# Hot-feature ids in rows of 128 with two unused columns behind each

### What is the reference?

```python
e = jnp.stack([tbl_0[ids[:, 0]], ..., tbl_25[ids[:, 25]]], axis=1)
sd = jnp.einsum('bfd,bd->bf', e, dense)
ss = jnp.einsum('bfd,bgd->bfg', e, e)
iu, ju = jnp.triu_indices(26, k=1)
z = jnp.concatenate([dense, sd, ss[:, iu, ju]], axis=1)
h = jnp.concatenate([z, dense], axis=1)
h = jnp.maximum(h @ W_top1 + b_top1, 0.0)
h = jnp.maximum(h @ W_top2 + b_top2, 0.0)
y = h @ W_top3
```

### What does the change do?

The fp16 ids of a tile stand in six rows of 130 columns, of which 128 are used, where they stood in 768 columns without gaps. ScalarE writes them so, and VectorE's comparison reads three such rows; its destination is the same memory as before.

```diff
-        hot_ids16 = [sb(f"hot_ids16_{u}", [K, HOT * P], fp16) for u in range(2)]
+        hot_ids16 = [sb(f"hot_ids16_{u}", [K, HOT * (P + 2)], fp16) for u in range(2)]
...
-                at = sum(len(group) for group in HOT_GROUPS[:g]) * P
+                at = sum(len(group) for group in HOT_GROUPS[:g])
+                found = hot_ids16[u][:, :].rearrange("k (s b) -> k s b", s=HOT)[:, :, 0:P]
...
-                    made = dve.tensor_scalar(onehot[g][:, to:to + n * P],
-                                             hot_ids16[u][:, at + lo * P:at + (lo + n) * P],
+                    made = dve.tensor_scalar(onehot[g][:, to:to + n * P].rearrange("k (s b) -> k s b", s=n),
+                                             found[:, at + lo:at + lo + n],
                                              row_of32[0:K, c:c + 1], None, ALU.is_equal)
...
-                copy(hot_ids16[u][:, :], hot_ids[u][0:K, :]).then_inc(hot_ids16_ready, 1)
+                copy(hot_ids16[u][:, :].rearrange("k (s b) -> k s b", s=HOT)[:, :, 0:P],
+                     hot_ids[u][0:K, :].rearrange("k (s b) -> k s b", s=HOT)).then_inc(hot_ids16_ready, 1)
```

### What did one profiled run look like?

One profiled execution on the slowest core, in us unless ns is written; L12 is line 12 of the kernel. 1 busy time (PEld: TensorE's weight loads), 2 busy tenths in 40 slices (PEclk: granted clock), 3 DMA queues, 4 the chain that ended last, 5 costly groups with the idle time before them and its releaser, 6 DMA issues.

```text
span 437.6 us, 11157 instructions
## 1 busy us (share of the span) xinstructions
PE 378.8 (87%) x4450; PEld 372.6 (85%) x4450; DVE 229.6 (52%) x572; ACT 178.5 (41%) x322; POOL 311.1 (71%) x331
## 2 busy tenths in 40 slices
PE   0076889989989898989899898989899898988597
PEld 0065888989989898989899898989899898988596
DVE  5566534765463727465564727374655636344052
ACT  3453341444353444344452534354443434346051
POOL 5877777777777777777777777777777777777210
PEclk9998899999999999999999999999999999999889
DMA  7994221323323232323223142323223231222100
GB/s 191 284 275 102 76 72 51 93 67 81 80 53 108 53 101 56 101 59 91 66 54 106 49 107 53 98 59 98 62 73 84 54 106 49 71 57 66 31 10 10
DMA packets 29510, 36.74 MB, mean 84 GB/s; under 512 B 8983, under 2 KB 21589, under 8 KB 29364
## 3 DMA queue, kind: packets, MB, share of 16 engines
q0 software_dynamic: 10368, 21.03, 18.4%
q1 hardware_dynamic: 17108, 9.95, 9.2%
q10 hardware_dynamic: 2016, 5.51, 4.0%
HBM read 33.37 MB, written 0.01 MB: 76 GB/s over the span
## 4 chain that ended last, share of the span: by engine, by line
PE 40%; POOL 38%; issue 16%; DMA 2%; DVE 2%; ACT 0%; POOLq 0%; DVEq 0%
POOL rows L314 38%; PE tp L634 16%; PE gp L664 12%; PE h1p L676 4%; PE tp L645 3%; DMA rows<-in_tbl,idx 2%; PE h2p L686 2%; PE h1p L674 1%; DVE feats L344 1%; PE gp L785 1%; DVE onehot L383 0%; ACT feats L515 0%; DVE w1z L390 0%; PE gp L776 0%; PE h1p L686 0%
## 5 line engine op out<-in xcount | busy, mean ns | idle before, releaser
L314 POOL DMA_INDIRECT rows<-in_tbl,idx x320 | 308.0, 963 | 99.3 <-issue 96.0
L664 PE MATMUL gp<-feats 128*123 128x104 f32 x1024 | 122.9, 278 | 21.2 <-ACT feats L515 8.6
L634 PE MATMUL tp<-onehot,table_part 125*128 125x128 bf16 x2304 | 135.0, 222 | 7.0 <-issue 6.1
L634 PEld LDWEIGHTS tp<-onehot,table_part 125*128 125x128 bf16 x2304 | 133.6, 100 | 7.8 <-issue 7.8
L664 PEld LDWEIGHTS gp<-feats 128*123 128x123 f32 x1024 | 118.0, 194 | 24.3 <-issue 24.3
L515 ACT ACTIVATE dots<-gp 27x208 f32<-27x208 f32 x128 | 79.3, 620 | 86.9 <-PE gp L664 86.2
L515 ACT ACTIVATE feats<-tp 128x256 f32<-128x256 f32 (+2 forms) x87 | 56.5, 722 | 141.8 <-PE tp L634 75.1
L344 DVE COPY feats<-tp 128x256 f32<-128x256 f32 (+2 forms) x89 | 54.8, 671 | 113.2 <-PE tp L634 69.5
L335 DVE COPY dots<-gp 27x208 f32<-27x208 f32 x128 | 77.3, 604 | 62.1 <-PE gp L664 61.2
L645 PE MATMUL tp<-ident,rows 128*128 128x128 f32 x320 | 49.3, 277 | 26.4 <-DMA rows<-in_tbl,idx 24.3
L383 DVE TENSOR_SCALAR onehot<-hot_ids,row_of 125x384 bf16<-125x384 f16 x256 | 66.0, 321 | 4.7 <-ACT hot_ids L515 4.7
(11 more groups left out here) (35 smaller groups left out, 65.1 us busy)
## 6 DMA issues: line engine op xcount, KB each, us to landing
hot_ids<-in_hot_ids ACTq DMA_DIRECT2D x14, 384.0 KB
rows<-in_tbl,idx POOLq DMA_INDIRECT x320
dots<-in_tbl SPq DMA_DIRECT2D x6, 448.0 KB
dense<-in_dense_by_tile SPq DMA_DIRECT2D x1, 1024.0 KB, 12.7
hot_ids<-in_hot_ids SPq DMA_DIRECT2D x2, 384.0 KB
z<-dots SPq DMA_DIRECT2D x16, 39.0 KB
w<-in_W_top SPq DMA_DIRECT2D x1, 512.0 KB
z<-dots SPq DMA_DIRECT2D x16, 30.0 KB
```

Of the source, the lines that this page charges most:

```text
L314: pool.indirect_dma_start(rows[u][:, row_at[f] * D:(row_at[f] + 1) * D], None, io[f"tbl_{f - 1}"][:, :], bass.IndirectOffsetOnAxis(idx[u][ ...
L634: last = pe.matmul(tp[b][:, s * P:(s + 1) * P], part[:, rows_at:rows_at + D], onehot[g][:, hots:hots + P], start=c == 0 and i == 0, stop=c ...
L664: last = pe.matmul(gp[h % 2][0:P - PAD + NF, c * P:c * P + PER * (NF - 1)], feats[u][:, b * PAD:(b + PER - 1) * PAD + NF], batch[:, b:b + ...
```

### How long did it take before?

| | before |
|---|---|
| median of 3 runs (lowest to highest) | 440.27 us (440.04 to 442.52) |
| the profiled execution's own time | 439.46 us |
| its span | 437.6 us |
| TensorE matmul busy | 378.8 us, 87% |
| VectorE busy | 229.6 us, 52% |
| ScalarE busy | 178.5 us, 41% |
| GpSimd busy | 311.1 us, 71% |

### Faster or slower?

The edit cost 1.5% of the run time.

The changed kernel took 447.05 us (median of 4 executions, 446.64 to 451.41), beside 441.39 us for the kernel before in the same comparison: a ratio of 1.0147, 95% interval 1.0084 to 1.0211. It is slower. The execution that the profile shows is the slowest of the four, 451.41 us with a span of 449.6; its TensorE had a mean granted clock of 0.966, the others 0.973, the profiled one of before 0.984.

What follows compares the result with a forecast made beforehand. It took GpSimd's gathers and TensorE's work as nearly level chains. TensorE grows by 10 us, less 3.4 of slack, less about 1 for overlaps: 440.3 + 5.6, near 445 us, range 437.5 to 449.

Steps and rivals of the forecast that it cites:

- its own sum, 440.3 + 5.6: Whole kernel: 440.3 us before, plus TensorE's 10 us growth less 3.4 slack and about 1 for overlaps.
- two chains nearly level: Per tile: GpSimd's gathers take about 25 us, TensorE about 24.2; TensorE starts behind and catches up only in the last.
- The slack: Last tile: TensorE waits 3.4 us for gathered rows, so it can lose about that before it alone sets the end.
- The rate of a comparison: VectorE's 256 one-hot comparisons: gaps in the source halve the column rate, estimated at 0.1 us more each.
- 12 comparisons delay the copy: Every second tile: 12 comparisons ahead of the copy add 1.2 us, in six such tiles 7 us.
- The 0.8 ns a column: VectorE's rate outside the fast form, from two 256-column copies in 0.81 us and two 128-column operations in 0.61 us.
- The first two tiles: Start of the kernel: the second tile, where 32 comparisons are crowded, adds about 3 us.
- The other side: Comparisons slow by 0.03 us or less, slack hides it, gathers are disturbed less; end 3 us earlier, about 437 us.

### Why was the prediction right, and in which sizes it missed?

The prediction said slower, 445 us (its own sum, 440.3 + 5.6, gives 445.9), in a range of 437.5 to 449. The kernel took 447.05 us beside 441.39 before (ratio 1.0147, interval 1.0084 to 1.0211).

**Main cause.** VectorE's comparisons became slower, and in every second tile 12 of them delay VectorE's last copy out of PSUM, for which TensorE's products of the features wait: 2.01 us instead of 1.30. Behind a wait of that length TensorE's granted clock often fell to half for some 3 us, which costs 1.63 us more each time. With all comparisons still slow, but three of them moved behind that copy, the kernel took 435.72 us. With all comparisons fast, but five unused ones put before that copy (waits of 2.07 to 2.44 us), it took 448.93 us; with three unused ones (1.65 to 1.74 us) 440.97 us, no loss. So the delay is what costs, once it is large enough, and not the slower comparisons as such.

**Where the time ends.** The prediction saw two chains nearly level, GpSimd's gathers and TensorE's work, with TensorE waiting 3.4 us for rows in the last tile. That held: after the change TensorE is late enough not to wait there. The slack was undersized. Behind those 3.4 us the clock also fell, and the last 64 products took 10.09 us; after the change they took 7.10. So the slack was worth 6.4 us: 3.4 of waiting and 3.0 of lower clock.

**The rate of a comparison.** It was put at 0.1 us more each, as a halved rate of its columns. A single one grew from 0.261 us to 0.365 at the least, as said, but in a row they grew from 0.27 to 0.335 each, and busy time by 77 ns each. This term was mis-sized: 12 comparisons delay the copy by 0.7 us and not 1.2, so 4.2 us in six tiles and not 7. Comparisons in a row overlap (after the change one takes 0.401 us in the mean, and six take 2.01), so the growth of one's length overstates what a row of them grows by. The 0.8 ns a column behind the estimate came from the copies that take 0.81 us for two; the two of the same shape just before the products take 1.02, which would have given 1.6 ns, so that the growth of a single one came out as said is in part luck.

**Why it slows.** Not the gaps: with two rows of 192 columns and gaps, a comparison took as long as before (65.6 us busy for all, 439.57 us). With three rows of 128 on both sides its least was 285 ns. Only three rows in the source against 384 unbroken columns in the destination gave 365 ns. The changed code names three rows on both sides; that the destination, without gaps, counts as one run of 384 is inferred from these times. The Trainium skill, "VectorE: DVE Perf Modes", section "What auto-detection actually checks", asks for outermost dimensions that are both even or equal, for the modes on both ports; three against 384 is neither. By that rule, these three traces agree.

**The first two tiles** were put at 3 us. Slow comparisons cost 1.0 us there, read in the kernel with three of them moved behind the copy, whose clock fell there no more than before the change.

**What was left out.** The falls of TensorE's clock had no term in the sum. In the profiled execution they cost 8.2 us in tiles 2 to 12 (five falls) and 2.9 us in tiles 0 and 1. The mean clock tells how long TensorE ran at half level: twice the missing share of the span. For a typical execution after the change (0.973 of 445.2 us) that is 24 us, for the profiled one before (0.984 of 437.6 us) 14 us. By this estimate the change brings 10 us more at half level, which cost 5.0 us, and the slow clock at the end that it removes is already taken off. The same reckoning for the profiled execution gives 8.3 us, and its trace 8.2 + 2.9 - 3.0 = 8.1. The sum would be 4.2 + 1.0 + 5.0 - 3.4 = 6.8 us, against 5.7 measured; the 1.1 us between them are not assigned. So in its size the forecast was lucky: two terms too high (by 3 us in the tiles and 2 in the first two) and the missing 5.0 us of clock stood against each other.

**The other side**, an end 3 us earlier since GpSimd is disturbed less, was given for comparisons that hardly slow. GpSimd was less disturbed, but with comparisons that do slow: its 320 gathers were busy for 305.7 and 305.9 us in the two kernels with slow comparisons, and for 308.0 to 310.0 in the five with comparisons as fast as before. With three comparisons moved behind the last copy, the kernel took 435.72 us with gapped ids and 440.46 us with unbroken ids, and the last gather was issued at 405.92 and at 410.07 us in the profiled executions. In the changed kernel it is of no use (407.55 us beside 407.95 before), as TensorE comes later than the gathers.

### What carries over to other kernels?

When an engine's instructions become slower, look for the place where they stand ahead of a copy that TensorE waits for, and count only those; moving three of sixteen behind the copy turned 447 us into 436. A wait grown from 1.3 to 2.0 us can cost more than three times its growth if TensorE's clock falls behind it; and slack at the end may hide a clock fall of its own, so it can be worth more than its wait (6.4 us here for a wait of 3.4). When adding padding to an operand, compare the number of rows on both sides of the VectorE instruction: here three against one unbroken run of 384 columns was slow, two against it as fast as before, and three against three nearly so.

### What did the runs show of the hardware that was not expected?

- TensorE's granted clock fell after waits of 2.0 us in five of six tiles, after waits of 2.07 to 2.44 us in four of six, after waits of 1.65 to 1.74 us in one of six, and after none of the waits of 1.30 us, all in the even tiles 2 to 12. In the last tile, before the change, it fell behind a wait of 3.4 us for gathered rows. It went to 0.50 some 2 us after the work had started again. What decides between a wait of 2.0 us with a fall and one without isn't shown by these runs, and in the first tiles a wait of 1.38 us before one-hot products was followed by a fall in the changed kernel (71.87 us) and by none in the kernel with three comparisons moved (69.61 us). The Trainium skill, "TensorE: Matmul & The Clock Gate", section "What's actually happening", says that a hardware block sets the clock by how busy TensorE has been recently; by that rule, these traces agree.
- The slowed comparisons are steady, those in the fast form are not, whether the ids have gaps or none. Of the two kernels with three comparisons moved behind the last copy, this is the line of the comparisons with gapped ids (the slowed form), and then with unbroken ids (the fast form), with least, median and greatest ns:

```profile
L387 DVE TENSOR_SCALAR onehot<-hot_ids,row_of x256: 358/402/417, 7.4 to 368.1; 125x384 bf16<-125x384 f16 x128
```

```profile
L383 DVE TENSOR_SCALAR onehot<-hot_ids,row_of x256: 260/309/549, 7.4 to 365.8; 125x384 bf16<-125x384 f16 x128
```

With fast comparisons of gapped ids, in two rows of 192, the greatest was 525 ns too, so it goes with the fast form and not with unbroken ids. As the gathers were also busy 2 to 4 us longer beside fast comparisons, the two engines seem to hold each other up in the fast form only. The Trainium skill, "SBUF — State Buffer", section "SBUF: two separate sides", tells of a pair of ports that VectorE's two-port modes and GpSimd lock against each other; these traces agree, though no run took that lock away alone.
